# Attention of a decoder block: softmax's division moved to the output, values packed high and low in one stationary operand, another order of the projections

### Which function is being tuned?

```python
# x (32, 256, 512); self-attention with 16 heads of 32, then a retention layer, then a mixture of experts
k, q, v = (x @ Wk.T), (x @ Wq.T), (x @ Wv.T)            # each reshaped to (b, t, 16, 32)
k, q = _ln(k, kln_w, kln_b), _ln(q, qln_w, qln_b)       # layer norm within each head
dot = jnp.einsum('bqhs,bkhs->bhqk', q, k) * scalefactor
dot = jnp.where(causal, -jnp.inf, dot)
attn = jax.nn.softmax(dot, axis=-1)
out = jnp.einsum('bhqk,bkhs->bqhs', attn, v).reshape(b, t, e)
x = _layernorm(x + out @ Wu.T)                          # the stage that the change touches
x = _layernorm(x + _L0_xattn_ref(x, ctx, ctx, ...))     # retention: untouched
x = _layernorm(x + _L0_ffn_ref(x, ...))                 # experts: untouched
```

### What does the change do?

The exponents are no longer divided by their sum. Each head's values product now has 65 columns of `v_pack` as stationary operand (32 high, 32 low, one more), and two moving parts (high and low probabilities) for each of the two key tiles: four matmuls, whose rows 0 to 31 and 32 to 63 are added afterwards. ScalarE copies the low rows to SBUF, VectorE adds the high rows (this replaces the high and low parts of the output for each pair of heads). Once for each sequence VectorE takes the reciprocals of all sums and widens them to 128x1024, TensorE transposes that in eight 128x128 pieces, VectorE multiplies the output by it, ScalarE makes the high part and GpSimd the low part of the result in two halves. The slots of the projections, of the output projection and their banks change. `oT_hi` and `oT_lo` have one buffer instead of two.

```diff
-        OUT_SLOTS = {7: 0, 9: 1, 11: 2, 13: 3, 15: 4, 1: 5, 3: 6, 5: 7}
-        QK_SLOTS, QK_BANK = (0, 2, 4, 6), (0, 1, 0, 1)
-        U_SLOTS, U_BANK = (8, 10), 1
-        TURN_SLOTS, TURN_BANK = (6, 8, 9, 11), 0
-        V_SLOTS, V_BANK = (12, 14), (1, 0)
+        OUT_SLOTS = {6: 0, 8: 1, 10: 2, 12: 3, 14: 4, 0: 5, 2: 6, 4: 7}
+        SUM_SLOTS = {7: 0, 9: 1, 11: 2, 13: 3, 15: 4, 1: 5, 3: 6, 5: 7}
+        QK_SLOTS, QK_BANK = (0, 1, 3, 4), (0, 1, 0, 1)
+        R_SLOTS = (6, 7)
+        TURN_SLOTS, TURN_BANK = (7, 8, 9, 11), 0
+        U_SLOTS, U_BANK = (10, 12), (1, 0)
+        V_SLOTS, V_BANK = (13, 14), (1, 0)
...
+            def out_lo(hj, par, k):
+                pool.wait_ge(s_ohi, 2 * (2 * hj + par) + k + 1)
+                cs = slice(2 * k, 2 * k + 2)
+                pool.tensor_tensor(oT_lo[:, cs], out[:, par, cs], oT_hi[:, cs].bitcast(F32), ALU.subtract).then_inc(s_olo, 1)
...
+                    if prev and s in (9, 10):
+                        out_lo(*before(hj, par), s - 9)
...
-            def out_hi(hj, par, p):
+            def low_rows(hj, par, p):
                 act.wait_ge(s_o, 8 * (2 * hj + par) + p + 1)
-                place, src = of_pair(oT_hi, par, p)
-                act.activation(place, src, ACT.Copy).then_inc(s_ohi, 1)
+                act.activation(low[:, p % 2], OB[p % 2][S:2 * S, :], ACT.Copy).then_inc(s_low, 1)
+
+            def out_hi(hj, par, k):
+                act.wait_ge(s_on, 2 * (2 * hj + par) + k + 1)
+                cs = slice(2 * k, 2 * k + 2)
+                act.activation(oT_hi[:, cs], out[:, par, cs], ACT.Copy).then_inc(s_ohi, 1)
...
+                    if prev and s in (8, 9):
+                        out_hi(*before(hj, par), s - 8)
...
-            def divide(g, slot):
-                dve.wait_ge(s_exp, g + 1)
-                dve.reciprocal(rden[:, slot], den[:, slot]).then_inc(s_rden, 1)
-                dve.wait_ge(s_rden, g + 1)
-                for t, cs in ((1, slice(0, 2 * P)), (0, slice(2 * P, 3 * P))):
-                    last = dve.tensor_scalar(prob[:, slot, cs], prob[:, slot, cs], rden[:, slot, t:t + 1], None, ALU.mult)
-                last.then_inc(s_pn, 1)
+            def reciprocals(hj, par):
+                dve.wait_ge(s_exp, 16 * (2 * hj + par + 1))
+                dve.reciprocal(rden[:], den[:, par]).then_inc(s_rden, 1)
+
+            def widen(hj, par):
+                dve.wait_ge(s_rden, 2 * hj + par + 1)
+                dve.wait_ge(s_store[par], 16 * (hj + 1))
+                dve.tensor_copy(x1_sb[:, par].rearrange("p t (h s) -> p t h s", h=HEADS),
+                                rden[:].unsqueeze(3).broadcast_to([P, TT, HEADS, S])).then_inc(s_wide, 1)
...
-            def out_lo(hj, par, p):
-                dve.wait_ge(s_ohi, 8 * (2 * hj + par) + p + 1)
-                (place, src), (high, _) = of_pair(oT_lo, par, p), of_pair(oT_hi, par, p)
-                dve.tensor_tensor(place, src, high.bitcast(F32), ALU.subtract).then_inc(s_olo, 1)
+            def out_sum(hj, par, p):
+                dve.wait_ge(s_low, 8 * (2 * hj + par) + p + 1)
+                rows, c = slice(S * (p // 2), S * (p // 2) + S), 2 * (p % 2)
+                dve.tensor_tensor(out[rows, par, c:c + 2].rearrange("p c t -> p (c t)"), OB[p % 2][0:S, :], low[:, p % 2],
+                                  ALU.add).then_inc(s_sum, 1)
+
+            def normalise(hj, par, k):
+                dve.wait_ge(s_rT, 2 * (2 * hj + par) + k + 1)
+                dve.wait_ge(s_sum, 8 * (2 * hj + par + 1))
+                cs = out[:, par, 2 * k:2 * k + 2].rearrange("p c t -> p (c t)")
+                dve.tensor_tensor(cs, PB[k][:], cs, ALU.mult).then_inc(s_on, 1)
...
             def turn_prob(g, slot, k):
-                pe.wait_ge(s_pn, g + 1)
+                pe.wait_ge(s_exp, g + 1)
...
             def values(g, par, s, k):
 
-                c, out = s % C, OB[s // 2 % 2][:, s % 2 * T:s % 2 * T + T]
-                fs = slice(c * P, (c + 1) * P)
+                rows = OB[s // 2 % 2][0:2 * S + 1, s % 2 * T:s % 2 * T + T]
+                first, second = (v_pack[:, par, 2 * S * (HEADS * t + head_of(s)):2 * S * (HEADS * t + head_of(s)) + 2 * S + 1]
+                                 for t in range(TT))
                 pe.wait_ge(s_plo, g + 1)
-                split_product(pe, out, [(v_hi[:, par, 0, fs], v_lo[:, par, 0, fs])],
-                              [(pT_hi[:, k, 0:T], pT_lo[:, k, 0:T])], stop=False)
-                last = split_product(pe, out[:, P:T], [(v_hi[:, par, 1, fs], v_lo[:, par, 1, fs])],
-                                     [(pT_hi[:, k, T:T + P], pT_lo[:, k, T:T + P])], start=False)
+                pe.matmul(rows, first, pT_hi[:, k, 0:T], start=True, stop=False, skip_group_check=True)
+                pe.matmul(rows, first, pT_lo[:, k, 0:T], start=False, stop=False, skip_group_check=True)
+                pe.matmul(rows[:, P:T], second, pT_hi[:, k, T:T + P], start=False, stop=False, skip_group_check=True)
+                last = pe.matmul(rows[:, P:T], second, pT_lo[:, k, T:T + P], start=False, stop=True, skip_group_check=True)
...
+            def turn_rden(hj, par, k):
+
+                pe.wait_ge(s_wide, 2 * hj + par + 1)
+                for c in (2 * k, 2 * k + 1):
+                    for t in range(TT):
+                        at = (c % 2) * T + t * P
+                        last = pe.transpose(PB[k][:, at:at + P], x1_sb[:, par, t, c * P:(c + 1) * P], idf[:])
+                last.then_inc(s_rT, 1)
...
+                    if prev and s in R_SLOTS:
+                        k = R_SLOTS.index(s)
+                        if proj:
+                            pe.wait_ge(s_var, 4 * n + 3 + k)
+                        else:
+                            pe.wait_ge(s_res, 2 * i - 2)
+                        turn_rden(*before(hj, par), k)
                     if proj and s in TURN_SLOTS:
                         g = TURN_SLOTS.index(s)
-                        if g == 0:
+                        if g:
+                            pe.wait_ge(s_val, 4 * n + g)
+                        elif prev:
+                            pe.wait_ge(s_on, 2 * i - 1)
+                        else:
                             pe.wait_ge(s_var, 4 * n + 3)
-                        else:
-                            pe.wait_ge(s_val, 4 * n + g)
                         turn(*nxt, g)
                     if prev and s in U_SLOTS:
                         t = U_SLOTS.index(s)
-                        if t == 1:
-                            pe.wait_ge(s_res, 2 * i - 1)
-                        elif proj:
-                            pe.wait_ge(s_var, 4 * n + 4)
-                        elif not here:
-                            pe.wait_ge(s_res, 2 * i - 2)
+                        if t == 1 and proj:
+                            pe.wait_ge(s_val, 4 * n + 4)
                         unite(*before(hj, par), t)
```

More of the change, by code:

```diff
@@ L100, in self_attention @@
         stack = sb("stack", [3 * S, 2, HC, C, T], F32R)
-        v_hi = sb("v_hi", [P, 2, TT, D], F32R)
-        v_lo = sb("v_lo", [P, 2, TT, D], F32R)
+        low = sb("low", [S, 2, 2 * T])
+        v_pack = sb("v_pack", [P, 2, TT * HEADS * 2 * S + 2], F32R)
+        v_parts = [v_pack[:, par, 0:TT * HEADS * 2 * S].rearrange("p (t h s) -> p t h s", t=TT, h=HEADS) for par in range(2)]
         nmax = sb("nmax", [P, 4, 2])
-        den = sb("den", [P, 4, 2])
-        rden = sb("rden", [P, 4, 2])
+        den = sb("den", [P, 2, TT, HEADS])
+        rden = sb("rden", [P, TT, HEADS])
         prob = sb("prob", [P, 4, 3 * P])
@@ L108, in self_attention @@
         pT_lo = sb("pT_lo", [P, 2, 3 * P], F32R)
-        oT_hi = sb("oT_hi", [P, 2, C, T], F32R)
-        oT_lo = sb("oT_lo", [P, 2, C, T], F32R)
+        out = sb("out", [P, 2, C, T])
+        oT_hi = sb("oT_hi", [P, C, T], F32R)
+        oT_lo = sb("oT_lo", [P, C, T], F32R)
         stats = sb("stats", [P, 2, 6])
@@ L159, in self_attention @@
         s_rden = sem("rden")
-        s_pn = sem("prob_normalised")
         s_pt = sem("prob_transposed")
@@ L164, in self_attention @@
         s_o = sem("out_pair")
+        s_low = sem("low_rows")
+        s_sum = sem("out_summed")
+        s_wide = sem("rden_widened")
+        s_rT = sem("rden_turned")
+        s_on = sem("out_normalised")
         s_ohi = sem("out_hi")
@@ L191, in heads, with head_of @@
             return ap[:].rearrange("p (h s) -> p h s", h=HEADS)
-        def of_pair(oT, par, p):
-            rows, c = slice(S * (p // 2), S * (p // 2) + S), 2 * (p % 2)
-            return oT[rows, par, c:c + 2].rearrange("p c t -> p (c t)"), OB[p % 2][rows, :]
+        def head_of(s):
+            return HC * (s % C) + s // C
         def all_steps(eng, step):
@@ L285, in _ @@
             pool.memset(one[:], 1.0).then_inc(s_power, 1)
+            pool.memset(v_pack[:, :, TT * HEADS * 2 * S:].bitcast(F32), 0.0).then_inc(s_power, 1)
             def split_x(hj, par, c):
@@ L319, in step @@
                 i = 2 * hj + par
```

(76 more changed lines are left out.)

### What does the profiler show before the change?

One profiled execution on the slowest core, in us unless ns is written; L12 is line 12 of the kernel. 1 busy time (PEld: TensorE's weight loads), 2 busy tenths in 40 slices (PEclk: granted clock), 3 DMA queues, 4 the chain that ended last, 5 costly groups with the idle time before them and its releaser, 6 DMA issues. The chain is left out here.

```text
span 4427.8 us, 86273 instructions
## 1 busy us (share of the span) xinstructions
PE 4148.8 (94%) x27584; PEld 3674.1 (83%) x27584; DVE 2984.5 (67%) x6946; ACT 2561.1 (58%) x7152; POOL 2201.1 (50%) x2334
## 2 busy tenths in 40 slices
PE   5999999999999987999999999999969999999998
PEld 4888888888888876889888988888858888888887
DVE  5888888888888886666666666666644444444444
ACT  4777777777777763344444444444436666666665
POOL 5556555655556522554454455545534444444443
PEclk9999999999999998999999999999969999999999
DMA  3433344334433434444544444444430111111111
GB/s 108 103 91 85 91 108 100 85 85 104 108 86 85 96 75 144 102 102 107 122 100 98 115 115 102 95 121 109 102 110 27 41 36 40 38 41 36 40 38 36
DMA packets 156248, 379.27 MB, mean 86 GB/s; under 512 B 32212, under 2 KB 36948, under 8 KB 154388
## 3 DMA queue, kind: packets, MB, share of 16 engines
q1 hardware_dynamic: 156196, 378.62, 33.8%
HBM read 126.84 MB, written 50.86 MB: 40 GB/s over the span
## 5 line engine op out<-in xcount | busy, mean ns | idle before, releaser
L1612 DVE TENSOR_TENSOR e_diff<-e_recon_bank,e_xT 128x512 f32<-128x512 f32 x512 | 332.8, 688 | 596.8 <-PE e_recon_bank L47 572.9
L963 ACT ACTIVATE r_sT_hi<-r_scores 128x384 fp32r<-128x384 f32 x512 | 251.4, 491 | 696.3 <-DVE r_scores L1075 696.3
L1564 ACT ACTIVATE e_diff<-e_diff,e_dcol 128x256 f32<-128x256 f32 x1024 | 509.0, 499 | 221.0 <-DVE e_diff L1612 221.0
L1075 DVE TENSOR_TENSOR r_scores<-r_scores,r_mtab 128x256 f32<-128x256 f32 x512 | 219.7, 429 | 379.0 <-PE r_scores L1225 379.0
L373 ACT ACTIVATE a_prob<-a_scores,a_nmax 128x256 f32<-128x256 f32 x512 | 242.0, 473 | 289.1 <-DVE a_nmax L435 289.0
L442 DVE TENSOR_SCALAR a_prob<-a_prob,a_rden 128x256 f32<-128x256 f32 (+1 forms) x1024 | 394.4, 427 | 18.1
L45 PE MATMUL a_proj<-a_w_hi,a_xt_hi 128*128 128x512 f32 x768 | 322.4, 420 | 73.8 <-DVE a_w_lo L524 32.1
L307 POOL TENSOR_TENSOR a_rstd<-a_var,a_power 128x16 f32<-128x16 f32 x128 | 373.1, 2915 | 10.0
L1527 POOL TENSOR_TENSOR e_h_hi<-e_h,e_ones 128x256 fp32r<-128x256 f32 x256 | 159.2, 622 | 418.0 <-ACT e_h L1557 418.0
L1083 DVE TENSOR_TENSOR r_sT_lo<-r_scores,r_sT_hi 128x384 fp32r<-128x384 f32 x512 | 282.2, 551 | 68.6 <-ACT r_sT_hi L963 65.2
L45 PE MATMUL e_recon_bank<-e_h_hi,e_dec_hi 128*128 128x256 f32 x1024 | 295.0, 288 | 34.4 <-POOL e_h_lo L1529 34.2
(11 more groups left out here) (215 smaller groups left out, 15054.3 us busy)
## 6 DMA issues: line engine op xcount, KB each, us to landing
a_stack<-a_qkT_hi SPq DMA_DIRECT2D x512, 128.0 KB, 2.5
r_stack<-r_qkT_hi SPq DMA_DIRECT2D x512, 128.0 KB, 2.4
r_xbuf<-x SPq DMA_DIRECT2D x65, 512.0 KB, 7.1
a_stack<-a_qkT_lo SPq DMA_DIRECT2D x256, 128.0 KB, 2.5
r_stack<-r_qkT_lo SPq DMA_DIRECT2D x256, 128.0 KB, 2.4
a_xt_raw<-xT SPq DMA_DIRECT2D x33, 512.0 KB, 6.6
r_ct_raw<-ctxT SPq DMA_DIRECT2D x33, 512.0 KB, 6.9
a_xtok<-x SPq DMA_DIRECT2D x32, 512.0 KB, 7.5
```

The lines of the kernel that those rows point to most:

```text
L963: act.activation(sT_hi[:, k], SB[k][:, 0:3 * P], ACT.Copy).then_inc(s_shi, 1)
L1075: dve.tensor_tensor(diagonal, diagonal, mtab[:].unsqueeze(1).broadcast_to([P, 2, P]), ALU.mult).then_inc(s_dec, 1)
L1564: last = act.activation(diff[:, k, c * T:(c + 1) * T], diff[:, k, c * T:(c + 1) * T], ACT.Square, bias=dcol[:, at:at + 1], accum_out=sq[:, ...
L1612: dve.tensor_tensor(diff[:, k], RB[k][:], xT[:, par, 2 * k:2 * k + 2].rearrange("p c t -> p (c t)"), ALU.subtract).then_inc(s_diff, 1)
```

### What were the times without the change?

| | before |
|---|---|
| time, median of 3 runs | 4432.29 us |
| time of the profiled execution | 4429.64 us |
| its span | 4427.8 us |
| PE / DVE / ACT / POOL busy over the span | 94% / 67% / 58% / 50% |
| busy from 110 to 1500 us (steady attention), of 1390 us | PE 1298.02, DVE 1228.37, ACT 1015.92, POOL 805.06 |
| granted TensorE clock there | 1.00 |
| ACT, a head, mean of one: exponent 128x256 / 128x128 (each with a read of its sum, about 200 ns) | 473 / 363 ns |
| ACT: raw projection and its square / high part of queries and keys / high part of the output | 596 + 582 / 632 / 586 ns |
| DVE: row maxima / low part of probabilities / low part of the output 32x512 | 421 + 280 / 548 / 686 ns |
| POOL: power of the variance / its multiplication | 2915 / 1051 ns |

### What did the forecast say?

TensorE and VectorE were both taken to nearly bound attention. 33 + 13.7 = 46.7 us a sequence, 3.0 us less than before, times 32 sequences gave 96 us, taken as 92 us: 4340 us, range 4250 to 4430.

### What happened to the run time?

Change in run time: +2.3%.

The changed kernel takes 4533.68 us (median of 4 runs, 4526.93 to 4540.3), the kernel before 4430.93 us beside it: ratio 1.0232, 95% interval 1.0214 to 1.0249. The forecast was 4340 us, range 4250 to 4430.

A forecast was written before the change was run, and what follows sets the result against it.

The forecast's parts named there:

- TensorE's saved work: Values product: two of six matmuls a head removed, 3.7 us a sequence, less 0.7 us for eight added transposes; net 3.0 us.
- VectorE leaves the path: Attention: VectorE loses reciprocal and divisions, 10.6 us a sequence, gains about 3 us; projections' waits for it, 2.8 us each, mostly go.
- The stretch from the last query/key projection to the output projection: Slots 5 to 9: 12.5 us of ScalarE, 1.2 us of GpSimd, 7.2 us of TensorE work, some 6.5 us idle a sequence.
- The rest of the sequence: Each attention sequence outside the stretch without projections: packs to about 33 us.
- The small waits: TensorE's small waits at the values product: some of them should go too; no size given.
- The strongest way to the other side: Attention: small waits stay, output chain adds idle in slots 5 to 9; 50.5 us a sequence, 4458 us; slower 0.16.

### Why was the prediction wrong?

The forecast was faster by 92 us; the kernel became 103 us slower. **The main cause of the measured outcome:** the new chain (turned reciprocals, multiplication, high part, low part) stands too late in the engines' in-order queues, so that TensorE waits for it twice in every sequence, 2.8 us for the multiplied output and 2.0 us for its low part, and its clock then falls to half (from 500 to 900 us after all eight waits of the first kind and four of eight of the second). With the chain moved one slot earlier, and not one instruction more or less, the kernel took 4420.7 us, 4.9 us below the kernel before beside it, where the changed kernel was 102.8 us above.

That makes it slower. That it is not faster even with the chain in time has a second reason, in the sum of the forecast. The sum was 33 + 13.7 = 46.7 us a sequence; measured, from output projection to output projection, were 36.3 + 16.9 = 53.2 us, so both terms were too small by about the same.

Point by point:

- **TensorE's saved work, forecast as 3.0 us a sequence: right in size.** A values product spans 0.36 us instead of 0.64, 4.5 us a sequence, and the eight transposes cost about 0.7 us. With the chain in time TensorE is busy 43.3 us of a sequence instead of 46.4. But with two matmuls put back in each product (2.7 us of work a sequence) the kernel lost only 1.2 us a sequence, the clock a little higher: more than half of the saved work does not show.
- **VectorE leaves the path: half right.** Its load went from 1228 to 854 us busy in 1390, and TensorE's waits for the residual (56.1 us over 28 sequences) disappeared. But TensorE's longest wait now ends with VectorE's multiplication (2.8 us a sequence), and the wait for the values' low part grew from 0.8 to 1.4 us.
- **The stretch from the last query/key projection to the output projection, forecast as 13.7 us with 6.5 us of idle TensorE: a step that failed, and the one that makes the kernel slower.** It measured 16.9 us on average over 26 sequences, 17.0 in the one from 923 to 940 us. The step added up ScalarE's work as if ScalarE were never idle. There it was idle 1.31 us before its first affine step (scale and bias of the turned queries), because it waited for TensorE, which waited for VectorE's multiplication, which stood in slot 7 behind the sum that waits for ScalarE's copy of the low rows. The error was to count the load of one engine where several in-order queues wait for each other in a ring. With the chain one slot earlier the same stretch took 13.5 us (927.39 to 940.90) and 13.8 on average, the forecast number. In part that is luck: in this sequence TensorE had 9.0 us of work in it and 4.5 of idle time, not 7.2 and 6.5, and GpSimd, forecast to add 1.2 us, was busier (12.7 us) than ScalarE (12.1).
- **The granted clock was left out.** It was 1.00 over attention before (110 to 1500 us), and the forecast does not speak of it. It is 0.95 after, with 0.50 for some 3 us behind most of the long waits; the first output projection of a sequence took 3.7 us on average (4.46 in one of them) in place of 2.9. Filling the waits with matmuls whose result is not used gave back 22 us, so this is about a fifth of the loss and not its main part. The Trainium skill, "TensorE: Matmul & The Clock Gate", section "What's actually happening", says that a gate sets the array's clock by how busy it has lately been, 1.2 GHz after idling and 2.4 GHz when busy; the trace agrees: TensorE was busy 0.00 us from 928 to 930 and 0.07 us from 938 to 940, and the granted clock then fell to 0.50. The Trainium skill, "TensorE: Matmul & The Clock Gate", section "Wait — 56ns, not 53.3ns?", puts matmuls with N columns N / 1.2 GHz apart at the low clock, 427 ns for 512; the projection's starts at 942.06 and 942.48 are 0.42 us apart.
- **The rest of the sequence, "packs to about 33 us": the other step that failed, and the one that leaves no gain.** It measured 36.3 us on average in the changed kernel, and 36.1 with the chain earlier. No row stood behind the 33, and it does not agree with the rows that were at hand. With the 7.2 us of work counted in the other stretch it gives TensorE 40.2 us of work a sequence. But TensorE was busy 46.4 us of a sequence before (1298 of 1390 us, times 49.7), and 3.0 less is 43.4; with the chain earlier it measured 43.3. The forecast's own 6.5 us of idle time on top make 49.9 us, no gain over 49.7, and a sequence with the chain earlier measured 49.9. The small waits did not vanish with VectorE's load either.
- **The strongest way to the other side was named, and was close to this one:** chain and small waits adding up, with 50.5 us a sequence and 4458 us. It was given the smaller chance and was still too mild by 2.6 us a sequence, of which the clock is a part.
- **The new order alone** makes the old kernel 66 us slower, 4492.0 us, with VectorE full of divisions in the five slots without a projection (15.7 of 16 us busy) and with waits for ScalarE's affine step. How much of that the changed kernel pays is not shown: with the same order and the chain earlier the time is 0.13% below the kernel before, and what the new arithmetic gains and the order costs in it was not taken apart. Whether the new arithmetic would gain more in the old order stays open. By the code it can't simply be put there, since the turned reciprocals need the two banks that the projections of slots 4 and 6 occupy.

### What carries over to other kernels?

When work moves from many small places into one chain across several in-order engines, write down for each link the slot in which its input is ready and the slot in which it stands, before adding up loads; one link a slot too late cost 65 us here, and one line took it back. Judge TensorE's saved work by the stretch it is saved in: where another engine or a chain ends last, it buys idle time, and long idle time can cost the clock on top. A load count says what a stretch can come to when nothing stands late (13.7 us forecast, 13.5 reached), not its time; count every engine in it, GpSimd too. And check such a sum against the busy time of the profile before: the work that it leaves to TensorE (40.2 us) must be what was measured less what is saved (46.4 - 3.0).

### What did the runs show of the hardware?

Long waits did not make the clock fall every time. With the reciprocals alone moved, TensorE waited 2.32 us before a turn at 601.7 us and 2.04 us before the output projection at 605.4 us, and no 2-us window between 560 and 650 us shows a clock below 0.9; from 550 to 556 us and from 652 to 656 us, at the same places of neighbouring sequences, it is between 0.50 and 0.58. In the changed kernel between 500 and 900 us it fell after all eight waits of 2.75 to 2.82 us and after four of eight waits of 1.97 to 2.05 us; with the whole chain earlier, after five of eight waits of 2.3 us.

A stationary operand of 65 columns loads faster than one of 128, and the 128-column matmuls behind it come closer. Groups by shape of the changed kernel, 200 to 1600 us (busy, mean ns | idle before):

```profile
L613 PEld LDWEIGHTS a_out<-a_pT_hi,a_v_pack 128*65 128x65 f32 x422 | 61.1, 145 | 0.0
...
L47 PEld LDWEIGHTS a_proj<-a_w_hi,a_oT_lo 128*128 128x128 f32 x213 | 45.3, 213 | 11.5
```

In packed stretches the loads take 0.137 and 0.188 us (the means above hold loads at the lower clock too), and the two 128-column matmuls of a product start about 0.06 us ahead of what follows, where the kernel before had 0.11 us for two of its three. That is why the product shrank by 0.28 us and not by the 0.23 us that was forecast.

ScalarE's instructions overlap: the 0.49 us high part at 928.66 is followed by the exponent at 929.04. The Trainium skill, "ScalarE: Activation LUTs", section "What ACT_TABLE_LOAD costs", gives about 93 ns for this overlap; here it is 0.11 us.
